# Routing inside the attention loop of a decoder layer, and half of the second-layer expert weights loaded during the attention

## The edit

Three things are changed.

1. The normalisation, transposition and router product move into the attention loop, tile by tile, three steps behind: VectorE only centres a tile (`center`), between the two maxima; TensorE transposes it after the first score part (`turn_tokens`, 2 transposes) and multiplies it by the router after the transposed queries (`route`, 2 float32 matmuls), both in `bank[7]`; ScalarE copies it after the query rows (`keep_tokens`); VectorE keeps 8 raw logits after the second maximum (`keep_logits`). The deviation is multiplied in once for all tiles after the loop. The last three tiles pass through the same steps behind the loop. The integer casts also move into the loop, to step 2.
2. The chain behind the logits is rewritten: running sums by doubling (`shifted_sum`) for the tiles and for the experts, the tile counts taken up by TensorE, block and place by an integer shift and a mask, two small bfloat16 values (first token of the tile, place in it) in `held` instead of three float32 ones, and `onepos` in bfloat16. Mean and deviation of each token are stored beside its row: a row of `x2_rows` has 258 words, ScalarE's queue stores the two columns for all 2048 tokens (8 bytes each) in one DMA, and GpSimd waits for that store too. The expert of each block is worked out before the row numbers.
3. The buffers in the upper half of the arena are reordered, so that the place of the first four (`EARLY`) 1 MB blocks of second-layer weights is free when the loop starts; SP issues them there. The other four stay behind the last weighted values; the biases move to the last tile. `xs` now lies in `xres`.

```
@@ SP
+            sp.wait_ge(S("gate_mm"), NT // 2)
+            sp.wait_ge(S("v_tail_ready"), B)
+            for e in range(EARLY):
+                sp.dma_start(w2[:, e, :, :], a["W2T"][e].rearrange("(f p) d -> p f d", p=P)).then_inc(S("w2_loaded"), 16)
             for t in range(NT):
+                if t == NT - 1:
+                    sp.wait_ge(S("q_mm"), NT)
+                    for e in range(NE):
+                        sp.dma_start(b2_rows[:, e, :], a["b2"][e].partition_broadcast(P)).then_inc(S("w2_loaded"), 16)
                 sp.wait_ge(S("x2_ready"), t + 1)
-                sp.dma_start(x2_rows[t * P:(t + 1) * P, :], xres[:, t, :]).then_inc(S("x2_stored"), 16)
+                sp.dma_start(x2_rows[t * P:(t + 1) * P, 0:D], xres[:, t, :]).then_inc(S("x2_stored"), 16)
             sp.wait_ge(S("pv_mm"), NT)
-            for e in range(NE):
+            for e in range(EARLY, NE):
...
@@ GpSimd
+            pool.memset(hot_pad[:, 0:PADS, :], 0.0)
-            pool.wait_ge(S("x2_stored"), 16 * NT)
+            pool.wait_ge(S("x2_stored"), 16 * (NT + 1))
...
@@ ScalarE
+            def keep_tokens(t):
+                act.wait_ge(S("x3_turned"), t + 1)
+                if t >= 2:
+                    act.wait_ge(S("route_mm"), t - 1)
+                act.activation(xcT[:, t % 2, :, :], bank[7][:, D:2 * D].rearrange("p (k n) -> p k n", k=KD), ACT.Copy).then_inc(S("x3T_ready"), 1)
             for t in range(NT):
                 if t + 2 < NT:
                     keep_q_rows(t + 2)
+                if t >= 3:
+                    keep_tokens(t - 3)
                 if t:
                     keep_o(t - 1)
...
+            act.dma_start(x2_rows[:, D:ROW].rearrange("(t p) c -> p t c", p=P), mv[:, :, :]).then_inc(S("x2_stored"), 16)
@@ VectorE
+            def center(t):
+                dve.wait_ge(S("bn_done"), 2 * NT + t + 1)
+                i = dve.bn_aggr(mv[:, t, :], stats[:, t, :]).then_inc(S("ln_agg"), 1)
...
+                dve.tensor_scalar(xc[:, t % 2, :], xres[:, t, :], mv[:, t, 0:1], None, ALU.subtract).then_inc(S("x3_ready"), 1)
+            def keep_logits(t):
+                dve.wait_ge(S("route_mm"), t + 1)
+                dve.tensor_copy(route_raw[:, t, :], bank[7][:, 0:NE]).then_inc(S("logits_ready"), 1)
             for t in range(NT):
                 if t + 1 < NT:
                     max_scores(t + 1, 0)
+                if t >= 2:
+                    row_stats(t - 2)
+                    center(t - 2)
+                if t + 1 < NT:
                     max_scores(t + 1, 1)
+                if t >= 3:
+                    keep_logits(t - 3)
+                if t + 1 < NT:
                     add_max(t + 1)
...
                 if t >= 1:
                     weigh(t - 1)
-                if t >= 2:
-                    row_stats(t - 2)
...
+            link(dve.tensor_tensor(logits, route_raw, along(mv[:, :, 1], NE), ALU.mult))
+            link(dve.tensor_tensor(logits, logits, across(br_row, NT), ALU.add))
...
+            link(shifted_sum(sum_a, hot_pad, NT, 1))
+            link(shifted_sum(sum_b, sum_a, NT, 2))
+            link(shifted_sum(sum_a, sum_b, NT, 4))
+            shifted_sum(sum_b, sum_a, NT, 8).then_inc(dve_once, reached("prefix_ready"))
+            dve.wait_ge(pe_once, at("count_mm_1"))
+            link(dve.tensor_tensor(blocks_c, along(bank[5][:, 0:NE], NT), across(thr, NE), ALU.is_gt))
+            link(dve.tensor_reduce(blk_sums[:, 0, H0:], blocks_c, AX, ALU.add))
+            for src, dst, by in ((0, 1, 1), (1, 2, 2), (2, 1, 4)):
+                link(dve.tensor_tensor(blk_sums[:, dst, H0:], blk_sums[:, src, H0:], blk_sums[:, src, H0 - by:H0 + NE - by], ALU.add))
...
             link(dve.tensor_tensor(slot_t, slot_t, hot, ALU.mult))
             link(dve.tensor_reduce(slot_f, slot_t, AX, ALU.add))
+            link(dve.tensor_scalar(slot_int, slot_f, -1.0, None, ALU.add))
+            dve.tensor_scalar(blk_of, slot_int, 7, None, ALU.logical_shift_right)
+            link(dve.tensor_scalar(pos_of, slot_int, P - 1, None, ALU.bitwise_and))
+            link(dve.tensor_tensor(in_block, along(blk_of, NB), across(blk_n, NT), ALU.is_equal))
+            dve.tensor_tensor(held[:, :, 0, :], in_block, along(first_f, NB), ALU.mult)
+            dve.tensor_scalar(held[:, :, 1, :], in_block, place_f, None, ALU.mult).then_inc(dve_once, reached("held_ready"))
...
+            link(dve.tensor_reduce(found, bank[7][:, 0:2 * NB].rearrange("p (a n) -> p n a", a=2), AX, ALU.add))
@@ TensorE
+            def turn_tokens(t):
+                pe.wait_ge(S("x3_ready"), t + 1)
+                pe.wait_ge(S("qmax_ready"), min(t + 4, NT))
+                pe.wait_ge(S("logits_ready"), t)
+                for k in range(KD):
+                    m = pe.transpose(bank[7][:, D + k * P:D + (k + 1) * P], xc[:, t % 2, k * P:(k + 1) * P], ident[:, :])
+                m.then_inc(S("x3_turned"), 1)
+            def route(t):
+                pe.wait_ge(S("x3T_ready"), t + 1)
...
+                for k in range(KD):
+                    m = pe.matmul(bank[7][:, 0:NE], xcT[:, t % 2, k, :], w_route[:, k, :], start=(k == 0), stop=(k == KD - 1))
+                m.then_inc(S("route_mm"), 1)
                     scores(t + 1, 0)
+                if t >= 3:
+                    turn_tokens(t - 3)
...
                     turn_queries(t + 2)
+                if t >= 3:
+                    route(t - 3)
                 scores_by_key(t)
...
+            turn_tokens(NT - 3)
             weigh(NT - 1)
+            route(NT - 3)
             turn_out(NT - 1)
+            turn_tokens(NT - 2)
+            route(NT - 2)
+            turn_tokens(NT - 1)
+            route(NT - 1)
+            pe.wait_ge(dve_once, at("hot_ready"))
+            pe.matmul(bank[4][:, 0:NT * NE], tri_le[:, :], hot.rearrange("p t e -> p (t e)"), start=True, stop=False)
+            pe.wait_ge(dve_once, at("prefix_ready"))
+            pe.matmul(bank[5][:, 0:NE], ones[:, :], sum_b[:, PADS + NT - 1, :], start=True, stop=True).then_inc(pe_once, reached("count_mm_1"))
+            pe.matmul(bank[4][:, 0:NT * NE], ones[:, :], sum_b[:, PADS - 1:PADS + NT - 1, :].rearrange("p t e -> p (t e)"), start=False, stop=True
+                      ).then_inc(pe_once, reached("count_mm_2"))
```

More of the change, by code:

```diff
@@ L182, in build @@
         place[0] = UP
-        wq_dense = cut([KD, D])
         wk_dense = cut([KD, D])
@@ L187, in build @@
         ctxT = cut([B, KD, LK])
-        after_loads = place[0]
-        X_WORDS = KD * NG * P + B * KD * P + B * NG * LK + B * NG * P + 2 * B * XH * 32
-        place[0] = after_loads + X_WORDS
-        after_x = place[0]
-        sig = cut([B * T])
+        wk_pad = cut([KD, NG * P])
+        tail_ctx = cut([B, KD, P])
         greater = cut([2, T // 2]).bitcast(BF16)
@@ L201, in build @@
         ones_bf = cut([1]).bitcast(BF16)
+        EARLY = 4
+        assert place[0] >= UP + EARLY * NFF * D
+        qT_at = place[0]
+        sig = cut([B * T])
+        keys = cut([B, NG, LK])
+        key_tail = cut([B, NG, P])
+        v_main = cut([B, XH, 32])
+        v_tail = cut([B, NG, P])
+        wq_dense = cut([KD, D])
         assert place[0] <= 2 * NE * KD * FF
@@ L1371, in _ @@
-            link(dve.memset(first_blk[:, 0:1], 0.0))
-            link(dve.tensor_reduce(first_blk[:, 1:], blocks_c, AX, ALU.add))
-            for e in range(1, NE):
-                link(dve.tensor_tensor(first_blk[:, e + 1:e + 2], first_blk[:, e + 1:e + 2], first_blk[:, e:e + 1], ALU.add))
-            link(dve.tensor_tensor(slot_t, bank[4][:, 0:NT * NE].rearrange("p (t e) -> p t e", e=NE), before[:, 0:NT, :], ALU.add))
-            link(dve.scalar_tensor_tensor(slot_t, across(first_blk[:, 0:NE], NT), float(P), slot_t, ALU.mult, ALU.add))
+            dve.wait_ge(dve_once, at("hot_ready"))
@@ L1386, in _ @@
-            link(dve.scalar_tensor_tensor(slot_f, in_blk, -float(P), slot_f, ALU.mult, ALU.add))
-            for src, row in ((nrm[:, 5, :], 1), (nrm[:, 0, :], 2)):
-                dve.tensor_tensor(held[:, :, row, :], held[:, :, 0, :], along(src, NB), ALU.mult).then_inc(S("route_step"), 1)
-                links[0] += 1
-            dve.wait_ge(S("route_step"), links[0])
-            dve.tensor_tensor(held[:, :, 0, :], held[:, :, 0, :], along(token_f, NB), ALU.mult).then_inc(dve_once, reached("held_ready"))
@@ L1392, in _ @@
-            for j in range(NT // GT):
-                dve.tensor_tensor(onepos[:, GT * j:GT * (j + 1), :], along(slot_f[:, GT * j:GT * (j + 1)], P), across(slot_n, GT), ALU.is_equal
-                                  ).then_inc(S("onepos_ready"), 1)
-            dve.wait_ge(pe_once, at("found_mm"))
-            link(dve.tensor_copy(found, bank[7][:, 0:3 * NB].rearrange("p (a n) -> p a n", a=3)))
-            link(dve.tensor_scalar(nowhere, found[:, 0, :], 0.0, float(NOWHERE), ALU.is_equal, ALU.mult))
@@ new lines, in _ @@
+            link(dve.tensor_tensor(in_block, along(blk_of, NB), across(blk_n, NT), ALU.is_equal))
```

(26 more changed lines are left out.)

168 lines of the change are left out of this document (77 added, 91 removed).

## The program it belongs to

```
x = x + xattn(layernorm(x), ctx, mask, ...)
x = x + ffn(layernorm(x), ...)

def ffn(x, Wr, br, W1, b1, W2, b2):
    logits = x @ Wr.T + br                      # 8 experts
    expert = argmax(logits)                     # the first of equals
    h = relu(x @ W1[e].T + b1[e])               # 256 -> 1024
    return (h @ W2[e].T + b2[e])[expert, token] # 1024 -> 256
```

## The kernel as it stood

| | us |
|---|---|
| median of the timed executions | 808.42 |
| timed executions | 810.31, 804.08, 808.42 |
| the profiled execution's own time | 804.19 |
| its span | 802.4 |
| TensorE busy in the span | 688.3 |
| VectorE busy | 411.0 |
| ScalarE busy | 279.2 |
| GpSimd busy | 219.4 |

### Its profile

How to read it: one execution, slowest core, us unless ns; L and a number is a source line. 1 busy time by engine, 2 the same in 40 slices (tenths; PEclk the granted TensorE clock), 3 DMA queues, 4 the chain that set the end, 5 groups by cost and what they waited for, 6 DMA issues and landing times.

```text
span 802.4 us, 13673 instructions
## 1 busy us (share of the span) xinstructions
PE 688.3 (86%) x4846; PEld 537.1 (67%) x4847; DVE 411.0 (51%) x956; ACT 279.2 (35%) x558; POOL 219.4 (27%) x223
## 2 busy tenths in 40 slices
PE   0999958999999688999867999998673899999996
PEld 0944424776676547676545777777673899999995
DVE  5469995665665462305524445545336444444441
ACT  1288751222222431202633455454310233233320
POOL 1900006677766480011200000000100223322321
PEclk9999987999999985959957999999755799999998
DMA  5000001111112290000000000000490111101110
GB/s 198 1 0 0 1 1 59 48 52 39 39 57 61 68 405 2 0 3 0 1 1 1 15 16 15 21 15 16 153 339 1 28 35 39 34 31 32 35 26 0
DMA packets 36300, 37.89 MB, mean 47 GB/s; under 512 B 4727, under 2 KB 32700, under 8 KB 36252
## 3 DMA queue, kind: packets, MB, share of 16 engines
q1 hardware_dynamic: 33036, 32.11, 12.1%
q0 software_dynamic: 2208, 5.12, 2.2%
q10 hardware_dynamic: 1008, 0.03, 0.1%
HBM read 26.77 MB, written 5.11 MB: 40 GB/s over the span
## 4 chain that ended last, share of the span: by engine, by line
PE 59%; DVE 15%; issue 14%; POOL 7%; ACT 3%; DMA 2%; POOLq 0%; SPq 0%; DVEq 0%; ACTq 0%
PE banks L1991 11%; PE banks L2002 10%; DVE arena L980 5%; PE banks L1857 3%; PE banks L1767 3%; DVE ybuf L1270 2%; PE banks L1833 2%; PE banks L1878 2%; POOL arena L420 2%; PE banks L1883 2%; PE banks L1896 2%; DVE arena L992 2%; PE banks L1892 2%; POOL arena L405 2%; PE banks L1707 2%
## 5 line engine op out<-in xcount | busy, mean ns | idle before, releaser
L2002 PE MATMUL banks<-arena,prob_b 128*128 x368 | 83.1, 379 | 0.0
L1991 PE MATMUL banks<-ybuf 128*128 128x128 f32 x560 | 80.9, 281 | 0.0
L1991 PEld LDWEIGHTS banks<-ybuf 128*128 128x128 f32 x560 | 74.4, 198 | 1.1
L2002 PEld LDWEIGHTS banks<-arena,prob_b 128*128 128x128 f32 x368 | 68.2, 190 | 8.4
L1517 PE MATMUL banks<-featT,ybuf 128*128 128x512 f32 x160 | 71.1, 608 | 0.5 <-DVE dts L956 0.5
L878 ACT ACTIVATE prob_b<-banks,gate_w 128x128 f32<-128x128 f32 x92 | 26.2, 367 | 117.0 <-PE banks L1991 117.0
L1270 DVE TENSOR_REDUCE ybuf<-banks 128x12 f32<-128x1848 f32 (+1 forms) x32 | 46.2, 1442 | 31.6 <-PE banks L1857 31.6
L1517 PEld LDWEIGHTS banks<-featT,ybuf 128*128 128x128 f32 x160 | 31.1, 195 | 39.7 <-issue 39.5
L544 POOL DMA_INDIRECT out<-featT,dts x23 | 23.3, 1015 | 122.9 <-DVE featT L1450 122.9
L524 POOL TENSOR_TENSOR xres<-xres,ybuf 128x256 f32 x16 | 11.6, 724 | 152.1 <-DVE ybuf L1290 152.1
L980 DVE SCALAR_TENSOR_TENSOR arena<-arena,conv_w 128x512 f32<-128x512 f32 x72 | 48.9, 744 | 7.5 <-ACT arena L593 7.5
(11 more groups left out here) (341 smaller groups left out, 1438.5 us busy)
## 6 DMA issues: line engine op xcount, KB each, us to landing
arena<-W1T SPq DMA_DIRECT2D x8, 1024.0 KB, 13.4
arena<-W2T SPq DMA_DIRECT2D x8, 1024.0 KB, 11.8
arena<-arena SPq DMA_DIRECT2D x16, 384.0 KB, 3.1
xres<-x SPq DMA_DIRECT2D x4, 512.0 KB, 5.7
x_rows<-xres SPq DMA_DIRECT2D x16, 128.0 KB, 1.7
ybuf<-attn_in_wT SPq DMA_DIRECT2D x1, 1288.0 KB, 11.5
featT<-b SPq DMA_DIRECT2D x8, 128.0 KB, 5.6
w_out<-attn_out_wT SPq DMA_DIRECT2D x1, 512.0 KB, 12.5
```

The lines of the kernel that those rows point to most:

```text
L1991: m = pe.matmul(bank[2 * p + half][:, f * P:(f + 1) * P], w1_now[k][p][:, (4 * half + f) * P:(4 * half + f + 1) * P], xsT[:, p, k, :], sta ...
L2002: m = pe.matmul(bank[4 + p][:, 0:D], hidT[:, p, f, :], w2_of[:, ds(e * NFF + f, 1), :].rearrange("p a n -> p (a n)"), start=(f == 0), stop ...
```

## On the chip

Run time went down by 3.6%.

| | before | changed |
|---|---|---|
| median of the timed executions, us | 806.53 | 779.02 |
| range (4 executions each) | 804.08 to 810.31 | 773.11 to 779.11 |
| span of the profiled execution | 802.4 | 771.2 |

The medians are 27.5 us apart, a ratio of 0.966. The ratio of the means is 0.964, with a 95% interval of 0.957 to 0.970: the change makes the kernel faster. The forecast was 780.0 us, and its sum 27.5 us.

A forecast was written before the change was run, and what follows sets the result against it. TensorE was taken to bound attention and experts, with 54.2 us of small dependent routing steps between. Gains of 30.9 us less 3.3 in the loop made 27.5 us, so 780 us from the mean 807.6; range 771 to 790, at 80%.

The forecast's parts named there:

- Period and loop: Attention loop: added transposes and router product lengthen a tile from 8.75 to 9.0 us, costing 3.3 us in all.
- Rival 1: Attention loop: the inserted steps don't hide and cost 12.4 us instead of 3.3, giving 789 us; chance 10%.
- VectorE's window between the maxima: Attention loop: statistics, aggregate and centring, 1.0 to 1.1 us, fit into VectorE's 1.36 us idle between the two maxima.
- Last statistics to argmax: Behind the loop: from the last tile's statistics to the argmax 4.3 us instead of 25.6, a gain of 21.3 us.
- The chain: Routing from counts to found rows: rewritten steps gain 2.3, 0.9, 0.3, 1.55 and 4.5 us; fetch part stays 7.6 us.
- bfloat16 price: Product with `onepos`: no row priced bfloat16 instructions; zero and the float32 price, 0.22 us each, both give 3.45 us.
- The early weights: Second-layer weights: no gain by themselves; issuing 4 MB early gives 15 us of slack before first use instead of 3.
- The statistics' store: Store GpSimd awaits before the first fetch: lands at 587, 5 us early, beside the weights; cost 0.
- Rival 2: Before the first fetch: the statistics' store is late at 0.21 us a piece, 15 us lost, 795 us; chance 6%.
- The experts' stretch: Expert matmuls to the end: bound by TensorE, unchanged, starting at half clock again.
- Rival 3: Attention loop: TensorE loses its clock, some 8 us more a tile, up to 880 us, slower than before; chance 2%.
- rival 4: Routing still stands behind the loop, so only the shorter chain is saved, 6 us, giving 801 us; chance 2%.

The follow-up runs named there:

- route_early: The changed kernel with the router product placed before the second score part; period 9.480 us against 8.940, attention 131.85 us.
- route_twice: The changed kernel with each router product made twice in its place; period 9.244 us, 0.30 us more, attention 129.45 us.
- loop_only: The kernel before with part 1 of the change alone (routing in the loop); median 784.64 us beside 799.10, ratio of means 0.988.
- found_f32: The changed kernel with `onepos` and `held` in float32 instead of bfloat16; argmax to first fetch 17.24 us, 4.66 more.
- early0: The changed kernel with all eight blocks of second-layer weights behind the last weighted values, none early; last statistics to end 202.15 us, 4.0 more.
- stats_twice: The changed kernel with the statistics' store made twice, both awaited by GpSimd; argmax to first fetch 15.53 us, 2.95 longer.
- warm_start: The changed kernel with 27 products that nothing reads on TensorE before the input transposes; median 773.88 us beside 775.59 for the unaltered changed kernel.
- behind_fill: The kernel behind with 26 products that nothing reads in TensorE's idle routing time; median 771.81 us beside 806.17 for the kernel before.
- behind: The changed kernel with block experts worked out after the row numbers and first expert matmuls before the second block's transposes; routing 21.57 us, median 771.99 us.
- behind_fill_warm: The kernel behind_fill with the unread start products of warm_start as well; median 771.94 us beside 803.88 for the kernel before.

## Afterwards

### Why the prediction was right, step by step

- **Period and loop.** Forecast 9.0 us and 3.3 in all; measured 8.94 and 2.84. The transposes cost 0.18 us a step, not 0.22; their own piece is 0.37, and the query rows behind them give 0.19 back, which I had not foreseen. The router product was priced at 0.43 and takes 0.35; it was counted at 0.05 a step and costs nothing. route_early and route_twice show why: the wait for the second maximum carried it, with next to nothing to spare. Rival 1 (12.4 us) did not happen.
- **VectorE's window between the maxima.** Counted at 1.0 to 1.1 us in 1.36 idle; measured 503.06 + 0.35 - 502.39 = 1.02 us, and the second maximum still finds VectorE idle for 0.60 us:

```profile
502.39 0.42 DVE L1302 BATCH_NORM_STATS2 stats<-xres 128x6 f32<-128x256 f32 x1
...
503.06 0.35 DVE L1328 TENSOR_SCALAR ybuf<-xres,mv 128x256 f32<-128x256 f32 x1
...
504.01 0.80 DVE L1292 TENSOR_REDUCE ybuf<-banks 128x4 f32<-128x616 f32 x1 [0.60 <-PE banks L1883]
```

- **Last statistics to argmax.** Forecast 4.3, measured 4.58; gain 21.0 for 21.3. loop_only has it alone and shows that it needs nothing of the rest.
- **The chain.** Counts to the blocks' comparison 1.94 us (forecast 2.1), blocks 1.25 (1.25), slots 1.17 (1.2), block, place and `held` 1.65 (1.75), one-hot to found rows 3.25 (3.45), from there to the experts 7.53 (7.6). Most were priced from a row of an instruction of like kind and width, the last was taken over from before, and none is off by more than 0.2.
- **bfloat16 price.** This row was missing, and both ends gave the same. It is 0.33 us for four at half clock, 0.08 each, against 7.03/32 = 0.22 in float32; found_f32 confirms 4.7 us for this step.
- **The early weights.** Here a step failed, though the sum did not feel it. The slack without them was given as 3 us: 8 MB landing at 600, first use at 603. early0 shows the landing at 606.0, and the first use in the changed kernel is at 599.3, 600.8 on early0's scale: 5 us late, and 4.0 us lost at the end. I had divided the weights alone by 345 GB/s, and left out what else is in the queues and how long the last of it takes to land. I had also not asked who shares the DMA engines meanwhile: the first fetch does, 3.3 us longer in early0. With the early four the engines are full until about 590 and the first use is at 599.3, so the slack is some 9 us and not 15. In the sum none of it shows, since I had left that part at its 7.6 us of before, and the early weights are what kept it there.
- **The statistics' store.** The sign was right, the margin was not. It takes 12.6 us from issue to landing where I had 8.9 (7.2 and 1.7 to land), and was issued at 575.2 instead of 578. It lands at 587.8, 1.4 us before the row numbers are ready at 589.3 and 2.4 before the fetch, where I had said 5 us before the fetch. The issue in the changed kernel, and its DMA queues from 572 to 596, the weights' (q1) and the store's (q10), with pieces, MB and the share of 16 engines' time:

```profile
x_rows<-mv ACTq DMA_DIRECT2D x1, 16.0 KB, 12.6
```

```profile
q1 hardware_dynamic: 5314, 5.24, 68.2%
q10 hardware_dynamic: 2064, 0.02, 4.9%
```

  By these shares a piece of the store holds an engine for 9 ns (24 us x 16 x 0.049 / 2064), the same as the small reads of the earlier trace rows, and a piece on q1 for 49. So the size of a piece was right; the wait between them was too small. Less the 1.7 us to land, 128 pieces take 85 ns each, so 76 ns of waiting, one and a half of the other queue's pieces where I had counted one. By the Trainium skill ("DMA: Bandwidth & Descriptors", Specifications) a transfer below 512 B makes the DMA do a read-modify-write; the trace shows no price for it in the 9 ns, and whether part of the 76 ns belongs to it is open: the second store's pieces, the last of them at about the weights' end, added only 3.9 us, 30 ns each. What such a write costs alone was not measured. Rival 2 was 1.4 us away, and stats_twice made it happen.
- **The experts' stretch.** Forecast as unchanged; 1.06 us less in this pair. The mean clock of 0.66 from 595 to 600 puts its rise at 598.4, 2.3 us behind the first expert matmul; the 0.91 of before puts it at 630.9, 4.7 us behind the earlier trace rows. Over all profiles that clock's rise moves the stretch by some 0.5 us for each us, up to 1.4 us with the routing unaltered (warm_start), so the 1.06 us can't be put down to the change; behind_fill shows what it is worth to have the clock up, 0.8 us of the changed kernel's stretch and 1.8 of `behind`'s.
- **Clock in the loop, and where the routing stands.** Rival 3 has no trace in the windows, 1.00 to the loop's end; rival 4 fell with the argmax at 577.67.
- **The sum against the median.** 27.5 us of stages forecast. The profiles give 31.22 - 2.84 = 28.4 for these two stages, the medians 27.5. The missing 0.9 is within the sizes above: routing gained 0.3 us more than the 30.9 forecast, and the loop cost 0.5 less. That the last digit agrees is luck: other executions of the changed kernel ran from 763.8 to 779.1 us.

### What to carry to other kernels

Work that is small and independent of its neighbours cost nothing here where it was placed in a wait that the loop already had, and its full length one instruction group away from it; the timeline shows which side of the wait is free. When a bulk load is called hidden, add up everything that is in the queues with it before saying when it lands, and ask which short transfer that others wait for will run beside it. And when a serial stretch ahead of a TensorE stage is shortened, see at which clock the stage now starts: part of the gain can be lost there, and matmuls that nobody reads kept the clock up here in both kernels that had them.

### What was not expected of the hardware

- **The clock's fall in the first 30 us doesn't depend on idle time alone.** By the lengths of the groups of 16 products of 128x8, it has fallen by 22 us in the kernel before and by 25 in warm_start. In the changed kernel it falls at about 28, when TensorE has worked since 18.5 us without a gap: the next 32 products take 5.62 us, where 32 at the upper level would take about 3.6 (an estimate from 16 in 1.85) and at the lower one 6.83, as in the kernel before. So idle time just before it did not bring that fall; what did stays open. Below, the first such group of the kernel before, and two groups of the changed kernel:

```profile
22.03 3.42 PE L1493 MATMUL banks<-ybuf,featT 128*128 128x8 f32 x16
```

```profile
21.79 1.85 PE L1519 MATMUL banks<-ybuf,featT 128*128 128x8 f32 x16
...
27.01 5.62 PE L1519 MATMUL banks<-ybuf,featT 128*128 128x8 f32 x32
```

- **The clock's row can be wrong at the start.** The window of the kernel before over that group shows 1.00, though its products take 3.42 us instead of 1.85. Ahead of the first change of the clock that the profile shows, the durations are the safer reading.

```profile
22.00:26.00 4.00, 4.00 (x22) 4.00 (x21) 0.98 (x3) 0.61 (x2) 4.00 (x4) 1.00 0.00 0
```

- **Untouched code moves by several us between kernels and executions.** The first attention addition lies between 435.7 and 450.7 us in thirteen profiles. In the fastest, behind_fill_warm, TensorE held 1.00 from 330 to 370 us, where the changed kernel had 0.74:

```profile
330.00:370.00 40.00, 34.64 (x162) 23.81 (x163) 12.67 (x50) 8.65 (x27) 7.40 (x18) 1.00 0.01 2
```

  No other profile has more than 0.79 there. Why this one kept the upper level stays open.
